# A graph attention kernel whose tiles are packed in the step that compares them, with every later stage one step nearer

## The chip, the cores and the metric

The kernel runs on one NeuronCore of a Trainium2 chip. The metric is the device time of one execution in microseconds, lower is better. The kernel before took 762.37 us (median of 3 runs, 762.05 to 764.35). The engines are called by their short names: PE (TensorE), DVE (VectorE), ACT (ScalarE), POOL (GpSimd) and SP (SyncE, which issues the plain DMAs).

## What is computed

```
h = max(layernorm(x), 0)                      # x: 8192 x 128
wh = (h @ weight) as 8192 x 4 heads x 32
e[i,j,head] = leaky_relu(parent[i,head] + child[j,head], 0.2)   # both are linear in wh
att = softmax over j of where(adj[i,j] > 0, e, -9e15)           # adj: 8192 x 8192 f32, about 4 ones a row
out = x + sum_j att[i,j,head] * wh[j,head]
```

The adjacency matrix is 8192 x 8192 floats, 268 MB, and holds some 33,000 ones. The kernel has to read all of it, and does little with all but a few of its elements.

## The kernel before

**Prologue.** The layer norm, the projection and the staging of a table of 8193 rows (132 floats each: `wh` and the child logits) in HBM. While it runs, the first four tiles of `adj` are loaded, and DVE compares tiles 0 and 1. It ends at about 53 us; the last piece of the table lands at 69 us, and only then can POOL gather from it.

**The tiles.** `adj` is walked in 64 tiles of 128 rows x 8192 columns (4 MB), each in four chunks of 2048 columns (1 MB). `adj_ring` holds two tiles, eight chunks. SP issues the load of chunk q of tile t + 2 when chunk q of tile t has been read (`load_tile`, L412): by ACT's `Sign` (L557) for its chunks, by DVE's `is_gt` (L750) for DVE's. The chunks go in the order 0, 1, 2, 3.

**The stages of a tile**, all at fixed distances, since one `step(i, r)` is written out for each engine and every engine runs its own list of instructions in order:

- compare (step t): the chunk becomes a bf16 0/1 matrix `edge`. ACT takes chunks 0 and 2 in two passes (`take_sign` L557, `keep_positive` L563), DVE chunks 1 and 3 in one (`convert`, L750).
- pack (`PACKED` = 1, step t + 1): PE turns the 8192 bits of a row into 1024 words (`begin_words` L1253, then `pack` L1264, four 512-column matmuls a chunk) in a PSUM buffer, of which there are two.
- search (`LISTED` = 2): DVE finds the words that are not zero (`find_words` L792), splits them into column numbers (`index`, L853), counts the edges of rows with more than 5 (L815), and PE (`sum_begin` L1273, `record_edges` L1280) and ACT (`keep_begin` L603, `keep_record` L607) turn that into a list of surplus edges shared by the tile. POOL then issues six gathers (five at L511, and at L518 a sixth, which holds the surplus edges).
- take (`TAKING` = 3): DVE reads the record (`take_surplus` L825) and makes the index of the sixth gather (L831). `take_surplus` is the first instruction of DVE's step; a step is counted from its start here.
- attend (`ATTENDED` = 4): DVE waits for the gathers, starting with the sixth (`spread_child_out` L877), and makes the softmax with help of ACT (`exponentials` L616) and PE (`return_child` L1287, `send_shares` L1293); `multiply` (L949, L953) is its last work of the step.
- sum (`SUMMED`, `KEPT` = 5): PE adds up (`add_up` L1300 to L1304), ACT writes the result into `x_all` (L620). SP sends the first three quarters of the results out only behind its last load of `adj` (L438).

DVE's list in one step mixes the search of one tile with the attention of another, operation by operation. Its first chunk stands behind `make_shares`, its second behind `sum_edge_share`. PE's list is: `return_child`, `add_up`, `begin_words`, chunk 0, `sum_begin`, chunk 1, `send_shares`, chunks 2 and 3, `record_edges`. After the steps 0 to 63 two more (`LISTED`) run without a tile to compare, and then tiles 62 and 63 are attended to by hand.

## Time and profile before

| | before |
|---|---|
| median of 3 runs | 762.37 us (762.05 to 764.35) |
| the profiled execution | 763.06 us, of which 761.2 us span |
| busy: DVE, PE, ACT, POOL | 89%, 74%, 72%, 62% of the span |
| DMA | 299.09 MB, 90.1% of 16 engines' span for the plain queue, 6.5% for the gathers |
| mean granted clock of PE | 0.838 |
| chain that ended last | DMA 55%, DVE 17%, PE 10%, waiting to issue 8%, POOL 6% |

The profile is one execution. Its "busy" shares are means over stages with different limits, the clock is in parts of full speed (2.4 GHz; half is 1.2 GHz), and the chain is the work that released the last instruction, followed backwards.

### The profile page before, as it was taken

The page shows a single profiled execution, that of the slowest core. Times are in us where ns is not written, and L with a number is a line of the kernel's source. Part 1 is how long each engine was busy: PE and PEld are TensorE (multiplying, and loading weights), DVE is VectorE, ACT ScalarE, POOL GpSimd, SP SyncE. Part 2 cuts the span into 40 slices and gives each one's busy share as a digit, 9 for nine tenths or more (in the row PEclk, how much of TensorE's full clock was granted, in tenths as well). Part 3 has the DMA queues.
Part 4 walks back from the last instruction along what each step waited for, and adds up shares of the span by engine and source line. Part 5 has one row for each costly group of instructions (what it writes and reads, how often), then busy time and mean ns, then how long its engine had stood idle before and what let it go on. Part 6 is the DMA issues. An engine that isn't in the chain of part 4 may idle for free.

```text
span 761.2 us, 12836 instructions
## 1 busy us (share of the span) xinstructions
PE 561.0 (74%) x2756; PEld 369.0 (48%) x2757; DVE 678.3 (89%) x2804; ACT 546.3 (72%) x663; POOL 472.1 (62%) x397
## 2 busy tenths in 40 slices
PE   1886678776887777787687777877787768767765
PEld 1762345543555555554454453554454445444444
DVE  8957699989999999989889989898989989988983
ACT  2857677778677887778877777778777877887810
POOL 3002677777777777766766666666656765666662
PEclk9996698889888888878879889879887887888987
DMA  8999899999999999999999999999999999999931
GB/s 316 427 419 425 354 408 415 412 413 416 415 413 415 414 416 412 414 413 416 415 414 415 416 415 415 413 416 416 415 414 415 416 414 415 416 414 415 391 95 26
DMA packets 53315, 299.09 MB, mean 393 GB/s; under 512 B 11071, under 2 KB 12735, under 8 KB 20530
## 3 DMA queue, kind: packets, MB, share of 16 engines
q1 hardware_dynamic: 41010, 281.36, 90.1%
q0 software_dynamic: 12288, 17.55, 6.5%
q8 instruction: 5, 0.08, 0.0%
q14 instruction: 12, 0.10, 0.0%
HBM read 298.78 MB, written 8.52 MB: 404 GB/s over the span
## 4 chain that ended last, share of the span: by engine, by line
DMA 55%; DVE 17%; PE 10%; issue 8%; POOL 6%; ACT 3%; POOLq 0%; SPq 0%; DVEq 0%; ACTq 0%
DMA adj_ring<-in_adj_dram 45%; DMA near_all<-table,edge_index 7%; POOL near_all L511 6%; DVE edge L750 4%; PE summed L1303 3%; PE words L1264 3%; DMA table<-near_all 2%; DVE found L792 2%; ACT edge L557 2%; DVE stats L708 2%; PE words L1253 1%; DVE work L739 1%; DMA x_all<-in_x_dram 1%; PE words L1226 1%; DVE work L949 1%
## 5 line engine op out<-in xcount | busy, mean ns | idle before, releaser
L511 POOL DMA_INDIRECT near_all<-table,index x320 | 400.1, 1250 | 254.4 <-issue 223.6
L1264 PE MATMUL words<-edge,eye_bits 128*128 128x512 bf16 x1024 | 274.2, 407 | 0.0
L557 ACT ACTIVATE edge<-adj_ring 128x2048 bf16<-128x2048 f32 x124 | 236.4, 1906 | 31.7 <-DMA adj_ring<-in_adj_dram 27.1
L563 ACT ACTIVATE edge<-edge 128x2048 bf16<-128x2048 bf16 x124 | 236.9, 1910 | 3.9
L750 DVE TENSOR_SCALAR edge<-adj_ring 128x2048 bf16<-128x2048 f32 x132 | 163.6, 1241 | 23.0 <-DMA adj_ring<-in_adj_dram 21.2
L1264 PEld LDWEIGHTS words<-edge,eye_bits 128*128 128x128 bf16 x1024 | 101.3, 113 | 131.6 <-issue 52.4
L1287 PE MATMUL small<-child_more,work 128*128 128x44 f32 x128 | 29.0, 318 | 160.5 <-DVE work L883 160.5
L1303 PE MATMUL summed<-work,eye 128*128 128x128 f32 x640 | 125.6, 369 | 1.0 <-DVE work L953 1.0
L1303 PEld LDWEIGHTS summed<-work,eye 128*128 128x128 f32 x640 | 117.2, 277 | 1.2 <-DVE work L953 1.2
L1287 PEld LDWEIGHTS small<-child_more,work 128*128 128x128 f32 x128 | 22.5, 221 | 164.7 <-DVE child_more L877 164.7
L792 DVE MAX8 found<-words 128x8 int32<-128x256 f32 x256 | 90.9, 417 | 4.8 <-PE words L1264 4.6
L518 POOL DMA_INDIRECT near_all<-table,edge_index x64 | 65.2, 1019 | 20.3 <-issue 20.3
L616 ACT ACTIVATE expd<-logit 128x64 f32<-128x64 f32 x64 | 16.4, 256 | 67.9 <-DVE logit L918 67.0
L603 ACT ACTIVATE carried<-small 128x1 f32<-128x1 f32 x64 | 11.0, 171 | 70.8 <-PE small L1273 70.8
L1253 PE MATMUL words<-pos_row,pos_weight 64*128 64x512 bf16 x128 | 55.4, 527 | 0.7 <-ACT parent L576 0.7
L949 DVE TENSOR_TENSOR work<-near_all,share 128x640 f32<-128x640 f32 x64 | 52.2, 816 | 0.0
L1273 PEld LDWEIGHTS small<-found,before 128*128 128x128 f32 x128 | 26.3, 214 | 26.8 <-DVE used L815 15.8
L1300 PE MATMUL summed<-x_all,eye 128*128 (+1 forms) x128 | 37.4, 382 | 0.0
L1304 PE MATMUL summed<-work 128*128 128x128 f32 x128 | 37.0, 388 | 0.0
L1304 PEld LDWEIGHTS summed<-work 128*128 128x128 f32 x128 | 31.9, 305 | 0.0
L1293 PEld LDWEIGHTS small<-share,work 128*128 128x128 f32 x128 | 24.1, 196 | 13.2 <-DVE share L932 5.1
L1280 PEld LDWEIGHTS small<-carried,work 128*128 128x128 f32 x128 | 24.4, 196 | 11.6 <-DVE work L870 3.2
(104 smaller groups left out, 780.2 us busy)
## 6 DMA issues: line engine op xcount, KB each, us to landing
adj_ring<-in_adj_dram SPq DMA_DIRECT2D x256, 1024.0 KB, 17.7
near_all<-table,index POOLq DMA_INDIRECT x320, 5.7
table<-near_all SPq DMA_DIRECT2D x4, 1056.0 KB, 11.8
x_all<-in_x_dram SPq DMA_DIRECT2D x4, 1024.0 KB, 10.9
out_dram<-x_all SPq DMA_DIRECT2D x3, 1024.0 KB, 18.1
near_all<-table,edge_index POOLq DMA_INDIRECT x64, 5.5
out_dram<-x_all SPq DMA_DIRECT2D x1, 512.0 KB, 23.1
out_dram<-x_all SPq DMA_DIRECT2D x1, 256.0 KB, 2.2
```

The lines of the kernel that those rows point to most:

```text
L511: pool.indirect_dma_start(near[k][:, s, :], None, table, bass.IndirectOffsetOnAxis(ap=index[k][:, s:s + 1].bitcast(U32), axis=0), bounds_c ...
L518: pool.indirect_dma_start(near[k][:, OWN, :], None, table, bass.IndirectOffsetOnAxis(ap=edge_index[k][:].bitcast(U32), axis=0), bounds_che ...
L557: nc.scalar.activation(edge[b][:, q * CHUNK:(q + 1) * CHUNK], adj_ring[:, b * CHUNKS + q, :], ACT.Sign) \
L563: nc.scalar.activation(edge[b][:, q * CHUNK:(q + 1) * CHUNK], edge[b][:, q * CHUNK:(q + 1) * CHUNK], ACT.Relu).then_inc(edges_by_scalar, 1)
L750: nc.vector.tensor_scalar(edge[b][:, q * CHUNK:(q + 1) * CHUNK], adj_ring[:, s, :], 0.0, None, ALU.is_gt).then_inc(edges_by_vector, 1)
L792: done = nc.vector.max(words_found[b][:, 8 * f:8 * f + 8], words[b][:, f * QUARTER:(f + 1) * QUARTER])
L949: nc.vector.tensor_tensor(product[b][:, 0:OWN, :].rearrange("p s (h f) -> p s h f", h=H), near[k][:, 0:OWN, 0:D].rearrange("p s (h f) -> p ...
L1253: nc.tensor.matmul(words[b][:, h * BANK:(h + 1) * BANK], pos_weight[:], pos_row[:, h * BANK:(h + 1) * BANK], start=True, stop=False)
L1264: done = nc.tensor.matmul(words[b][:, h * BANK:(h + 1) * BANK], eye_bits[:, c, :], edge[b][:, at:at + BANK], start=False, stop=(c == BITS ...
L1287: nc.tensor.matmul(child_back[k % 2], to_row[k], child_more[k % 2][:].rearrange("p s h -> p (s h)"), start=True, stop=True).then_inc(child ...
L1303: nc.tensor.matmul(summed[b][:, 0:D], eye[:], product[b][:, s, :], start=False, stop=False)
L1304: nc.tensor.matmul(summed[b][:, 0:D], to_row[k], product[b][:, OWN, :], start=False, stop=True) \
```

## The change

The comparing chunks are dealt out anew: ACT takes chunks 0 and 1, DVE chunks 2 and 3. A tile is packed in the step in which it is compared, searched one step on (before: two), taken two on (three), attended three on (four) and summed four on (five).

So that this fits, the lists of the engines are reordered. DVE compares its first chunk behind `split_codes` and so ahead of `sum_exps`, `join_codes`, `invert_sums`, `make_index` and `make_shares`, and `add_logits` moves ahead of `find_words`. ACT does `exponentials` and `keep_begin` between the two passes over its second chunk. PE packs in the order 0, 2, 1, 3, with `send_shares` ahead of chunk 2 and `record_edges` ahead of chunk 3. At the start, where nothing can be attended before the table is gathered from, no tile is attended in steps 0 to 4, tile 0 in step 5, and two tiles each in steps 6 (1 and 2) and 7 (3 and 4), the first of them by `attend_alone`. From step 8 on the distance is three. Behind the last tile one step less is run, because `LISTED` is 1.

```diff
@@ -43,12 +43,13 @@
     DH = D // H
     TILES = N // P
     LISTS = 4
-    PACKED = 1
-    LISTED = 2
-    TAKING = 3
-    ATTENDED = 4
-    SUMMED = 5
-    KEPT = 5
+    LISTED = 1
+    TAKING = 2
+    ATTENDED = 3
+    SUMMED = 4
+    FIRST_STEP = 5
+    DOUBLE_STEPS = (6, 7)
+    AT_STEP = {5: 0, 6: 2, 7: 4}
     PIECES = 4
     SET = TILES // PIECES
     GROUP = 4
@@ -63,8 +64,8 @@
     BITS = N // WORDS
     POS_BITS = 10
     assert WORDS == 1 << POS_BITS and D == P and POS_BITS + BITS < 24
-    VECTOR_CHUNKS = (1, 3)
-    SCALAR_CHUNKS = (0, 2)
+    VECTOR_CHUNKS = (2, 3)
+    SCALAR_CHUNKS = (0, 1)
     PER_CHUNK = CHUNK // WORDS
     TURN = WORDS // P
     TURNS = SET // TURN
@@ -348,6 +349,27 @@
 
             return LISTS * i + r - lag, (r - lag) % LISTS, i + (r - lag) // LISTS
 
+        def catches_up(i, r):
+            return isinstance(i, int) and LISTS * i + r in DOUBLE_STEPS
+
+        def attends(i, r):
+            t, k, n = at(i, r, ATTENDED)
+            if isinstance(i, int) and LISTS * i + r < FIRST_STEP:
+                return -1, k, n
+            if isinstance(i, int) and LISTS * i + r < 2 * LISTS:
+                t = AT_STEP[LISTS * i + r]
+                return t, t % LISTS, t // LISTS
+            return t, k, n
+
+        def follows(i, r):
+            t, k, n = at(i, r, SUMMED)
+            if isinstance(i, int) and LISTS * i + r <= FIRST_STEP:
+                return -1, k, n
+            if isinstance(i, int) and LISTS * i + r < 2 * LISTS:
+                t = AT_STEP[LISTS * i + r] - 1
+                return t, t % LISTS, t // LISTS
+            return t, k, n
+
         def is_early(t):
             return isinstance(t, int) and t < EARLY
 
@@ -622,18 +644,22 @@
 
             def step(i, r):
                 now, nk, n = at(i, r)
-                attended, ak, _ = at(i, r, ATTENDED)
+                attended, ak, _ = attends(i, r)
                 listed, fk, _ = at(i, r, LISTED)
-                kept, sk, _ = at(i, r, KEPT)
+                kept, sk, _ = follows(i, r)
+                if catches_up(i, r):
+                    exponentials(attended - 1, 1 - ak % 2)
+                    keep_out(kept - 1, 1 - sk % 2)
                 converting = is_tile(now) and not (isinstance(now, int) and now < 2)
                 for q in SCALAR_CHUNKS:
                     if converting:
                         take_sign(now, nk % 2, 2 * n + nk // 2, q)
+                    if q == SCALAR_CHUNKS[1] and is_tile(attended):
+                        exponentials(attended, ak % 2)
+                    if q == SCALAR_CHUNKS[1] and is_tile(listed):
+                        keep_begin(listed, fk % 2)
+                    if converting:
                         keep_positive(now, nk % 2, q)
-                    if q == SCALAR_CHUNKS[0] and is_tile(attended):
-                        exponentials(attended, ak % 2)
-                    if q == SCALAR_CHUNKS[0] and is_tile(listed):
-                        keep_begin(listed, fk % 2)
                 if is_tile(listed):
                     keep_record(listed, fk)
                     keep_ends(listed, fk % 2)
@@ -955,29 +981,47 @@
                                         share_edge[b][:].unsqueeze(2).to_broadcast([P, H, DH]), ALU.mult) \
                     .then_inc(product_made, 1)
 
+            def attend_alone(t, k):
+                b = k % 2
+                spread_child_out(t, k, t // LISTS)
+                make_to_row(t, k)
+                add_logits(t, k, t // LISTS)
+                add_more_logits(t, b)
+                leak_logits(t, b)
+                mask_logits(t, k)
+                find_max(t, b)
+                shift_logits(t, b)
+                sum_exps(t, b)
+                invert_sums(t, b)
+                make_shares(t, b)
+                pick_shares(t, k)
+                sum_edge_share(t, b)
+                multiply(t, k)
+
             def step(i, r):
 
 
                 t, k, n = at(i, r)
                 listed, fk, _ = at(i, r, LISTED)
                 taken_of, tk, _ = at(i, r, TAKING)
-                attended, ak, before = at(i, r, ATTENDED)
+                attended, ak, before = attends(i, r)
                 b, fb = k % 2, fk % 2
                 converting = is_tile(t) and not (isinstance(t, int) and t < 2)
                 finding, taking, attending = is_tile(listed), is_tile(taken_of), is_tile(attended)
                 if taking:
                     take_surplus(taken_of, tk)
+                    if catches_up(i, r):
+                        make_edge_index(taken_of, tk)
+                        attend_alone(attended - 1, (ak - 1) % LISTS)
                 if attending:
                     spread_child_out(attended, ak, before)
-                if taking:
+                if taking and not catches_up(i, r):
                     make_edge_index(taken_of, tk)
                 if attending:
                     make_to_row(attended, ak)
+                    add_logits(attended, ak, before)
                 if finding:
                     find_words(listed, fb)
-                if attending:
-                    add_logits(attended, ak, before)
-                if finding:
                     find_codes(listed, fb)
                 if attending:
                     add_more_logits(attended, ak % 2)
@@ -1002,6 +1046,8 @@
                     place_lone(listed, fb)
                 if finding:
                     split_codes(listed, fb, fk)
+                if converting:
+                    convert(t, b, 2 * n + k // 2, VECTOR_CHUNKS[0:1])
                 if attending:
                     sum_exps(attended, ak % 2)
                 if finding:
@@ -1012,8 +1058,6 @@
                     make_index(listed, fk)
                 if attending:
                     make_shares(attended, ak % 2)
-                if converting:
-                    convert(t, b, 2 * n + k // 2, VECTOR_CHUNKS[0:1])
                 if finding:
                     carry_more(listed, fb, fk)
                     compare_ends(listed, fb)
@@ -1305,10 +1349,14 @@
                     .then_inc(tile_summed, 1)
 
             def step(i, r):
-                packed, nk, _ = at(i, r, PACKED)
+                packed, nk, _ = at(i, r)
                 listed, fk, _ = at(i, r, LISTED)
-                attended, ak, _ = at(i, r, ATTENDED)
-                added, dk, _ = at(i, r, SUMMED)
+                attended, ak, _ = attends(i, r)
+                added, dk, _ = follows(i, r)
+                if catches_up(i, r):
+                    return_child(attended - 1, (ak - 1) % LISTS)
+                    add_up(added - 1, (dk - 1) % LISTS)
+                    send_shares(attended - 1, (ak - 1) % LISTS)
                 if is_tile(attended):
                     return_child(attended, ak)
                 if is_tile(added):
@@ -1318,14 +1366,15 @@
                     pack(packed, nk % 2, (0,))
                 if is_tile(listed):
                     sum_begin(listed, fk % 2)
-                if is_tile(packed):
-                    pack(packed, nk % 2, (1,))
                 if is_tile(attended):
                     send_shares(attended, ak)
                 if is_tile(packed):
-                    pack(packed, nk % 2, (2, 3))
+                    pack(packed, nk % 2, (2,))
+                    pack(packed, nk % 2, (1,))
                 if is_tile(listed):
                     record_edges(listed, fk)
+                if is_tile(packed):
+                    pack(packed, nk % 2, (3,))
 
             pe.wait_ge(masks_made, 3)
             pe.wait_ge(orders_made, 2)
```

## Rows read from the trace of the kernel before

**Rows 1.** The page, part 6: the sixth gather, its count, median us from issue to landing.

```profile
near_all<-table,edge_index POOLq DMA_INDIRECT x64, 5.5
```

**Rows 2.** Windows: stretch, length, busy by engine, granted clock, DMA share, GB/s.

```profile
83.00:93.00 10.00, 8.46 (x26) 3.78 (x26) 9.51 (x39) 4.51 (x7) 5.96 (x5) 0.58 0.79 296
...
281.00:391.00 110.00, 84.10 (x409) 57.71 (x410) 101.91 (x424) 85.56 (x96) 76.60 (x64) 0.82 1.02 415
```

**Rows 3.** Loads of `adj_ring` issued at 90:95 and 330:400: us from issue to landing.

```profile
DMA to landing us min/median/max: 5.3/7.5/8.6
...
DMA to landing us min/median/max: 17.1/19.3/20.7
```

**Rows 4.** Timeline: start and length (us) of `take_surplus` in steps 5, 6, 23, 63, 64, 65.

```profile
93.09 0.23 DVE L825 SCALAR_TENSOR_TENSOR chosen<-slot_of,edge_record 128x11 f32<-128x11 f32 x1
...
102.86 0.22 DVE L825 SCALAR_TENSOR_TENSOR chosen<-slot_of,edge_record 128x11 f32<-128x11 f32 x1
...
281.14 0.23 DVE L825 SCALAR_TENSOR_TENSOR chosen<-slot_of,edge_record 128x11 f32<-128x11 f32 x1
...
713.61 0.22 DVE L825 SCALAR_TENSOR_TENSOR chosen<-slot_of,edge_record 128x11 f32<-128x11 f32 x1
...
724.00 0.22 DVE L825 SCALAR_TENSOR_TENSOR chosen<-slot_of,edge_record 128x11 f32<-128x11 f32 x1
...
733.28 0.23 DVE L825 SCALAR_TENSOR_TENSOR chosen<-slot_of,edge_record 128x11 f32<-128x11 f32 x1 [0.50 <-ACT edge_record L607]
```

**Rows 5.** Timeline of ACT at the end of one step of the middle.

```profile
246.45 0.17 ACT L603 ACTIVATE carried<-small 128x1 f32<-128x1 f32 x1 [1.32 <-PE small L1273]
...
250.27 0.16 ACT L607 ACTIVATE edge_record<-small 128x13 f32<-128x13 f32 x1
```

**Rows 6.** Timeline: `make_shares`, `send_shares`, two packed chunks and `pick_shares` of one step.

```profile
98.64 0.23 DVE L932 TENSOR_TENSOR share<-expd,exp_inv 128x64 f32<-128x64 f32 x1
...
98.92 0.42 PE L1293 MATMUL small<-share,work 128*128 128x44 f32 x2
...
99.16 1.90 PE L1264 MATMUL words<-edge,eye_bits 128*128 128x512 bf16 x8
...
100.25 0.25 DVE L937 SCALAR_TENSOR_TENSOR share_more<-slot_of,edge_record,small 128x44 f32<-128x44 f32 x1
```

**Rows 7.** Timeline: from a step's attention to its index, and to POOL's gathers.

```profile
312.49 0.26 DVE L877 SCALAR_TENSOR_TENSOR child_more<-slot_of,edge_record,near_all 128x44 f32<-128x44 f32 x1
...
317.77 0.16 DVE L853 TENSOR_SCALAR index<-code_or 128x16 int32<-128x16 int32 x1
...
318.96 1.34 POOL L511 DMA_INDIRECT near_all<-table,index  x1 [1.83 <-issue]
...
326.60 1.03 POOL L518 DMA_INDIRECT near_all<-table,edge_index  x1 [0.30 <-issue]
```

**Rows 8.** Timeline of steps 2 and 3, ahead of any attention.

```profile
57.01 1.91 ACT L557 ACTIVATE edge<-adj_ring 128x2048 bf16<-128x2048 f32 x1 [4.50 <-PE words L1264]
57.07 1.43 DVE L792 MAX8 found<-words 128x8 int32<-128x256 f32 x4 [4.64 <-PE words L1264]
...
61.82 5.28 PE L1264 MATMUL words<-edge,eye_bits 128*128 128x512 bf16 x12
...
62.27 1.23 DVE L750 TENSOR_SCALAR edge<-adj_ring 128x2048 bf16<-128x2048 f32 x1
...
67.38 0.18 ACT L607 ACTIVATE edge_record<-small 128x13 f32<-128x13 f32 x1 [1.46 <-PE small L1280]
```

**Rows 9.** Timeline: DVE's wait for the first tile's gather, in step 4.

```profile
83.38 0.27 DVE L877 SCALAR_TENSOR_TENSOR child_more<-slot_of,edge_record,near_all 128x44 f32<-128x44 f32 x1 [5.00 <-DMA near_all<-table,edge_index]
```

**Rows 10.** Timeline: the last tile attended alone, its first and last instruction.

```profile
749.14 0.27 DVE L877 SCALAR_TENSOR_TENSOR child_more<-slot_of,edge_record,near_all 128x44 f32<-128x44 f32 x1 [0.91 <-DMA near_all<-table,edge_index]
...
754.53 0.28 DVE L953 TENSOR_TENSOR work<-near_all,share_edge 128x128 f32<-128x128 f32 x1
```

**Rows 11.** Timeline of SP: the results sent out behind the last load.

```profile
702.92 54.23 SPq L438 DMA_DIRECT2D out_dram<-x_all  x9
```

## The prediction

> **What bounds the kernel now.** I read the page for the shares, then the windows for the DMA share by stage, then the starts of `take_surplus`, which give every step's length, and last single steps in the timeline.
>
> The middle is bound by the stream of `adj`: at 281 to 391 us the DMA share is 1.02 at 415 GB/s [rows 2], a chunk lands 19.3 us after its issue [rows 3], so nearly the whole ring is queued, and steps 23 to 63 take (713.61 - 281.14) / 40 = 10.81 us each [rows 4]. But the engines are close behind. Steps 5 to 23 take (281.14 - 93.09) / 18 = 10.45 us [rows 4]; in them the queue only fills, from landings of 7.5 us [rows 3] on. So the engines' pace is 10.45, the stream's 10.81, and a lead of 0.36 us a step is all there is. The shortest step in the rows is 102.86 - 93.09 = 9.77 us [rows 4]. The stream has one hole, at 83 to 93 us (share 0.79 [rows 2]), when DVE waits 5.00 us in step 4 for tile 0's gather [rows 9].
>
> The end is latency: step 64 starts at 724.00, step 65 at 733.28 [rows 4], and 27.9 us later the span of 761.2 is over.
>
> **The change, part by part.** No byte and no operation on the data is removed. Four things move.
>
> *(a) The end.* The step that searches tile 63 is now step 64 and not 65: 733.28 - 724.00 = 9.3 us less [rows 4]. `add_logits` ahead of `find_words` gives back 0.2, so the end is 28.1 us behind the start of step 64.
>
> *(b) A step of the middle.* DVE's list is as long as before, but two covers go. `pick_shares` comes 1.38 us behind the end of `make_shares` [rows 6], because a 1.2 us chunk stands between; PE's `send_shares` ends at 99.34, 0.47 us behind it [rows 6]. Without the chunk, `carry_more` and `compare_ends` cover part of that, and some 0.3 us are waited. `add_logits` no longer fills the gap between `find_words` and `find_codes`: 0.1. So DVE needs 9.77 + 0.4 = 10.15 us.
>
> ACT and PE close a loop that is new: relu of chunk 1, pack of chunk 1, `record_edges`, `keep_record`, next step. Four passes of 1.94 and two small ones are 8.1 us; four matmuls at full clock about 1.0 (eight take 1.90 [rows 6]); record and copy 0.5: 9.6 to 9.9, hidden under DVE's 10.15. At half clock a chunk costs 4 x 0.44 = 1.76 [rows 8], so that a half-clock stretch on chunks 2 and 1 makes the step about 11.6; one at the step's start costs nothing, while before it did (ACT waits 1.32 us for `sum_begin`, and its two passes then end only at the record, 3.8 us on [rows 5]).
>
> The gathers are a second loop. From `spread_child_out` to the end of `index` it is 317.93 - 312.49 = 5.44 us, then 1.03 until POOL starts, 7.64 until it issues the sixth gather [rows 7], 5.5 until that lands [rows 1]: 19.6 us, for which there were two steps, thus 9.8 each. The chunk ahead of `make_index` adds 1.15, `add_logits` 0.1, and there are still two steps: 20.85 / 2 = 10.4 us. This is the nearest bound from below.
>
> I take 10.6: 10.4, and 0.2 for a half-clock stretch that falls on the two chunks in about every sixth step (1.2 us each). That is a choice; the ends are 10.4 (none) and 11.6 (every step), and it lies near the lower one because half clock comes now mostly behind PE's gap at the start of a step, and that gap becomes short.
>
> *(c) The first steps.* Before, ACT starts on tile 2 at 57.0 and DVE at 62.3 [rows 8], with only tile 0 searched. Now tile 0 is searched in step 1 and holds both engines ahead of tile 2. The search is as it was, from 57.07 to the record at 67.38, less chunk 3 of PE (1.76 of 5.28 us [rows 8]): step 2 starts at 65.6 and not at 57. PE then packs chunk 3, so the next search starts at 67.4. From there: DVE's first chunk after 4.8 us (5.2 before [rows 8], less what now stands behind it), its 1.2, PE's chunks 2 and 1 (1.9 or 3.5), the record 0.3: step 3 starts at 77.4 if half clock. Such a step is 9.3 to 11.6 us; with 10.5, step 5 starts at 98.5, against 93.09 [rows 4]. The 5.00 us of step 4 [rows 9] are saved, and this is within it. Loads for tile 4 are issued 9 us later, when the queue behind the table is running dry: a new hole in the stream.
>
> *(d) The double steps.* One tile attended alone costs 754.81 - 749.14 = 5.7 us where DVE does nothing else [rows 10]; I take 6. Nothing hides it, since DVE's own list is the bound there. Step 5 takes 10.4, steps 6 and 7 take 16.4 each: step 8 starts at 98.5 + 43.2 = 141.7, say 142. Before it started at about 93.1 + 3 x 10.4 = 124. The gathers are early enough: POOL has tile 4's sixth at about 123.
>
> **The sum.** The engines: step 64 starts at 142 + 56 x 10.6 = 735.6. The stream: step 8's last chunk is read at 151.2, so that tile 10's last load is issued then; it lands 5.3 us later (the least in the rows [rows 3]), and 53 tiles follow at 10.81: 729.4. A compare (1.2 us) and `multiply` (1.0) later step 64 starts, at 731.5. The later one counts: 735.6 + 28.1 = 763.7 us of span, against 761.2. The same execution has 763.06 - 761.2 = 1.9 around it, thus 765.6; the median is 0.7 below the profiled execution: 765. In short: 9.3 us gained at the end, 18 lost by step 8, of which the engines win back part, as they ran ahead of the stream before. The results sent behind the last load (SP, 702.92 on [rows 11]) share the queue with the last chunks before; with a short queue they no longer do, which is in the sum.
>
> A rule speaks against any gain: the Trainium skill (Perfetto Trace Analysis, "Identifying the Most-Contended Engine") says that kernels improve, in general, by improving the engine that is contended most. Here that is the DMA queue [rows 2], which the change doesn't relieve; by that rule the time would stay at 762.4, and the trace agrees for the middle, not for the 28 us behind the last load.
>
> **The rivals.**
>
> 1. *The stream stays the bound.* The step is at 10.4 or 10.5 and the engines catch up with it: step 64 at 731.5, span 759.6, time 761 (757 to 764). For it: DVE's own 10.15. Against: the gather loop, and that 56 steps have to win 0.1 each. Chance 0.2.
> 2. *The start is hidden.* If steps 2 to 7 cost no more than the ring of eight chunks can hide (step 8 by 133 or sooner), the stream ends when it did and the 9.3 us come out whole: 762.4 - 9.3 = 753 (750 to 757). For it: the ring holds 21 us of stream, and the 5.00 us wait goes. Against: at step 5 the queue is short already (7.5 us [rows 3]), so there is little in it. Chance 0.18.
> 3. *PE's clock on the new loop.* PE now waits for `make_shares` in the middle of its step, from about 5.3 to 7.1 us, and packs chunks 2, 1 and 3 behind that gap. If the clock falls behind it in half the steps, the step is 11.0: step 64 at 758, time 787 (775 to 795), much slower. It decides from one such step in three. For it: in this trace the half-clock stretches follow gaps of 2 to 3 us (0.82 mean clock [rows 2]). Against: the new gap is shorter. Chance 0.17. The Trainium skill (TensorE: Matmul & The Clock Gate, "HAM oscillation — how this bites in real kernels") tells of the clock falling with every idle gap of a loop; taken for every step, that is the 11.6 of (b).
>
> **How the numbers follow.** The forecast, the engines' line with steps of 10.5 to 10.75 and step 8 at 138 to 146, has 0.45 and its own range 759 to 774. All over, 754 to 779 leaves out half of rival 2 and two thirds of rival 3. A measurement of this kernel can tell 0.3%, 2.3 us. Faster than 760.1: rival 2 and 0.45 of rival 1, 0.27. Within 760.1 to 764.7: 0.55 of rival 1 and a fourth of the forecast, 0.22. Slower: the rest, 0.51.
>
> **What would show it.** In the profile after: step 2's `take_surplus` at 65.6, step 5's at 98.5, step 8's at 142; a stretch of DMA share well under 1 between 69 and 140 us; steps of 10.6 with `spread_child_out` waiting for the sixth gather and `pick_shares` for PE; landings that stay far below 19 us; step 64 at 735, and 28 us behind it the end. I am wrong if step 8 comes by 133, or if PE's `record_edges` and not the gather releases the steps of the middle, which is rival 3.

## The result: 10% slower, and the profile after

The changed kernel takes 839.58 us (median of 4 runs, 837.33 to 840.78) against 763.26 us beside it: 1.1004 times as long, 95% interval 1.0986 to 1.1022. The forecast was 765 us, in a range of 754 to 779. "Slower" was right; the size, 76 us where 2 to 3 had been forecast, was missed by far.

The page of the changed kernel, parts 1 to 4 and 6, has these lines:

```profile
span 837.8 us, 12845 instructions
...
PE 606.2 (72%) x2709; PEld 351.6 (42%) x2757; DVE 689.3 (82%) x2804; ACT 536.1 (64%) x663; POOL 453.3 (54%) x397
...
PEclk9987888778777887777778877787788777877887
...
DVE 49%; PE 39%; issue 8%; ACT 2%; DMA 1%; DVEq 0%; POOL 0%; POOLq 0%; SPq 0%; ACTq 0%
...
adj_ring<-in_adj_dram SPq DMA_DIRECT2D x256, 1024.0 KB, 6.3
```

DMA, which made up 55% of the chain before, has 1% of it. A load of `adj` lands after 6.3 us, the median of all; on the page of before it is 17.7, and 19.3 in the middle [rows 3]. So the queue is short, and the stream waits for the engines. PE's matmuls take more time at a mean granted clock of 0.799 against 0.838 (the trace holds 2709 of them, 2756 before).

The starts of `take_surplus` in steps 2, 8 and 64, in the timeline of the changed kernel (rows 4 and 8 are those of before):

```profile
65.25 0.23 DVE L851 SCALAR_TENSOR_TENSOR chosen<-slot_of,edge_record 128x11 f32<-128x11 f32 x1 [2.36 <-ACT edge_record L629]
...
140.27 0.23 DVE L851 SCALAR_TENSOR_TENSOR chosen<-slot_of,edge_record 128x11 f32<-128x11 f32 x1 [0.28 <-ACT edge_record L629]
...
809.52 0.23 DVE L851 SCALAR_TENSOR_TENSOR chosen<-slot_of,edge_record 128x11 f32<-128x11 f32 x1 [0.84 <-ACT edge_record L629]
```

Step 8 comes at 140.3 (forecast 142), and the end is 837.8 - 809.5 = 28.3 us behind step 64 (forecast 28.1). Between them lie 56 steps of (809.52 - 140.27) / 56 = 11.95 us, where I had 10.6. That term alone is 56 x 1.35 = 76 us.

One such step, with all that matters from `make_shares` to the next step's first instruction, in the timeline of the changed kernel (L851 is `take_surplus`, L585 ACT's second pass over chunk 1, L958 `make_shares`, L1337 `send_shares`, L1308 the packing, L1324 `record_edges`, L629 `keep_record`):

```profile
403.33 0.23 DVE L851 SCALAR_TENSOR_TENSOR chosen<-slot_of,edge_record 128x11 f32<-128x11 f32 x1 [0.84 <-ACT edge_record L629]
...
409.25 1.90 ACT L585 ACTIVATE edge<-edge 128x2048 bf16<-128x2048 bf16 x1
...
410.21 0.23 DVE L958 TENSOR_TENSOR share<-expd,exp_inv 128x64 f32<-128x64 f32 x1
...
410.49 0.66 PE L1337 MATMUL small<-share,work 128*128 128x44 f32 x2 [1.93 <-DVE share L958]
...
410.94 3.62 PE L1308 MATMUL words<-edge,eye_bits 128*128 128x512 bf16 x8
...
414.35 0.44 PE L1324 MATMUL small<-carried,work 128*128 128x13 f32 x2
...
414.64 1.81 PE L1308 MATMUL words<-edge,eye_bits 128*128 128x512 bf16 x4
...
414.83 0.18 ACT L629 ACTIVATE edge_record<-small 128x13 f32<-128x13 f32 x1 [3.68 <-PE small L1324]
...
415.05 0.23 DVE L851 SCALAR_TENSOR_TENSOR chosen<-slot_of,edge_record 128x11 f32<-128x11 f32 x1 [1.16 <-ACT edge_record L629]
```

PE waits 1.93 us for the shares, and then packs chunks 2 and 1 in 3.62 us, where eight such matmuls took 1.90 at full clock before [rows 6]. The step is closed by two engines in turn: DVE from `take_surplus` to the end of `make_shares` (403.33 to 410.44, 7.1 us), then PE up to the record and its copy (4.6 us). ACT is not in it: its last pass ends at 411.15, and it then waits 3.68 us for the record. In the chain above DVE has 49%, PE 39% and ACT 2%. The windows of this stretch (length, busy PE, PEld, DVE, ACT, POOL, then granted clock, DMA share, GB/s) show the clock:

```profile
403.30:407.30 4.00, 3.16 (x21) 2.07 (x19) 3.86 (x17) 3.97 (x5) 2.99 (x3) 1.00 0.95 341
407.30:410.60 3.30, 1.27 (x7) 0.80 (x7) 3.25 (x19) 3.30 (x5) 0.99 (x1) 0.82 1.04 407
410.60:414.30 3.70, 3.70 (x10) 1.73 (x11) 2.87 (x7) 0.55 (x1) 2.71 (x2) 0.50 0.99 393
```

PE is busy for 1.27 of 3.3 us, and right behind that the two chunks run at 0.50, which is 1.2 GHz. The same falls on the chunks behind `send_shares` in 55 of the 56 steps from 8 to 63 (more than half of the 4 us from the start of `send_shares` on is at half clock). The steps keep close to one length: those of 28 to 31 are 11.87, 12.07, 11.72 and 12.13 us, and so on to the end.

### The profile page after: what moved, and what is told of

It reads as the page before. It is cut to its first block, busy times and chain, and to the rows that moved or that the text cites. A ratio compares the mean times of both kernels' runs of the same rounds, so it can differ in the third digit from the quotient of the medians.

```text
span 837.8 us, 12845 instructions
## 1 busy us (share of the span) xinstructions
PE 606.2 (72%) x2709; PEld 351.6 (42%) x2757; DVE 689.3 (82%) x2804; ACT 536.1 (64%) x663; POOL 453.3 (54%) x397
## 4 chain that ended last, share of the span: by engine, by line
DVE 49%; PE 39%; issue 8%; ACT 2%; DMA 1%; DVEq 0%; POOL 0%; POOLq 0%; SPq 0%; ACTq 0%
PE words L1308 31%; DVE found L818 11%; DVE edge L776 9%; PE small L1337 4%; DVE codes_left L833 4%; DVE found L837 3%; DVE codes L823 3%; DVE stats L734 1%; DVE share L958 1%; PE small L1324 1%; DVE exp_sum L949 1%; DVE row_max L939 1%; DVE logit L929 1%; DVE logit L944 1%; DVE exp_inv L954 1%
## 5 line engine op out<-in xcount | busy, mean ns | idle before, releaser
L533 POOL DMA_INDIRECT near_all<-table,index x320 | 380.9, 1190 | 350.2 <-issue 303.0
L1308 PE MATMUL words<-edge,eye_bits 128*128 128x512 bf16 x977 | 366.2, 524 | 57.9 <-ACT edge L585 49.5
L585 ACT ACTIVATE edge<-edge 128x2048 bf16<-128x2048 bf16 x124 | 236.3, 1905 | 2.0
L1308 PEld LDWEIGHTS words<-edge,eye_bits 128*128 128x128 bf16 x1024 | 131.0, 142 | 226.3 <-issue 120.1
L629 ACT ACTIVATE edge_record<-small 128x13 f32<-128x13 f32 x64 | 11.7, 183 | 230.6 <-PE small L1324 230.6
L1337 PE MATMUL small<-share,work 128*128 128x44 f32 x128 | 39.2, 408 | 114.9 <-DVE share L958 114.9
L1347 PE MATMUL summed<-work,eye 128*128 128x128 f32 x640 | 85.8, 283 | 1.2 <-DVE work L979 1.2
L1347 PEld LDWEIGHTS summed<-work,eye 128*128 128x128 f32 x640 | 80.2, 200 | 1.4 <-DVE work L979 1.4
L1337 PEld LDWEIGHTS small<-share,work 128*128 128x128 f32 x128 | 29.6, 289 | 120.5 <-DVE share L958 120.3
L540 POOL DMA_INDIRECT near_all<-table,edge_index x64 | 65.6, 1026 | 19.5 <-issue 19.5
L851 DVE SCALAR_TENSOR_TENSOR chosen<-slot_of,edge_record 128x11 f32<-128x11 f32 x64 | 15.1, 236 | 64.4 <-ACT edge_record L629 64.4
L1324 PEld LDWEIGHTS small<-carried,work 128*128 128x128 f32 x128 | 34.8, 273 | 21.4 <-issue 16.8
L1297 PE MATMUL words<-pos_row,pos_weight 64*128 64x512 bf16 x128 | 39.4, 389 | 0.7 <-ACT parent L598 0.7
L963 DVE SCALAR_TENSOR_TENSOR share_more<-slot_of,edge_record,small 128x44 f32<-128x44 f32 x64 | 16.6, 259 | 26.1 <-PE small L1337 25.6
L1317 PE MATMUL small<-found,before 128*128 128x1 f32 x128 | 21.5, 237 | 14.3 <-DVE used L841 14.2
```

The costliest lines, as they stand in the source:

```text
L533: pool.indirect_dma_start(near[k][:, s, :], None, table, bass.IndirectOffsetOnAxis(ap=index[k][:, s:s + 1].bitcast(U32), axis=0), bounds_c ...
L540: pool.indirect_dma_start(near[k][:, OWN, :], None, table, bass.IndirectOffsetOnAxis(ap=edge_index[k][:].bitcast(U32), axis=0), bounds_che ...
L585: nc.scalar.activation(edge[b][:, q * CHUNK:(q + 1) * CHUNK], edge[b][:, q * CHUNK:(q + 1) * CHUNK], ACT.Relu).then_inc(edges_by_scalar, 1)
L1308: done = nc.tensor.matmul(words[b][:, h * BANK:(h + 1) * BANK], eye_bits[:, c, :], edge[b][:, at:at + BANK], start=False, stop=(c == BITS ...
L1317: nc.tensor.matmul(begin_sum, before[:], surplus[b], start=True, stop=True).then_inc(begin_summed, 1)
L1337: nc.tensor.matmul(share_sent[k % 2], to_edge[k], share[k % 2][:, OWN:SLOTS, :].rearrange("p s h -> p (s h)"), start=True, stop=True).then ...
```

## The experiments

The ratios are to the kernel before, run on the same chip beside each experiment. Theory after the result: the changed order is short enough at full clock, and the half clock on chunks 2 and 1 makes it 11.95 us. Rival: the order itself is too long a chain, at any clock.

### 1. Matmuls in the gap

```diff
+            def keep_busy(count):
+                for _ in range(count):
+                    nc.tensor.matmul(small[1][:, 256:512], eye_bits[:, 0, :],
+                                     eye_bits[:, 0:2, :].rearrange("p c j -> p (c j)"), start=True, stop=True)
...
                 if is_tile(attended):
+                    keep_busy(12)
                     send_shares(attended, ak)
```

> The changed kernel with 12 matmuls of 256 columns more in each step with an attended tile, between sum_begin and send_shares; they read constants and write PSUM columns that nobody reads. Clock theory: the steps of 11.95 us of the changed kernel come from the half clock on chunks 2 and 1, which follows PE's idle gap ahead of send_shares; with the gap filled, half clock goes from that place, a step takes 10.3 to 10.8 us, and the time is 760 to 780 us, although PE has more to do. Rival, the order: chunks 2 and 1 and record_edges behind send_shares are too long a chain at any clock; then the step stays over 11.3 us and the time over 800 us, and the added matmuls can only make it longer.

768.63 us, ratio 1.0088 (1.0069 to 1.0107). More work makes the changed kernel 71 us faster. The same stretch of a step, in its timeline (L1343 are the added matmuls):

```profile
421.05 1.47 PE L1343 MATMUL small<-eye_bits 128*128 128x256 bf16 x12
...
423.07 0.22 DVE L958 TENSOR_TENSOR share<-expd,exp_inv 128x64 f32<-128x64 f32 x1
...
423.35 0.42 PE L1337 MATMUL small<-share,work 128*128 128x44 f32 x2 [0.83 <-DVE share L958]
...
423.59 1.90 PE L1308 MATMUL words<-edge,eye_bits 128*128 128x512 bf16 x8
...
426.42 0.23 DVE L851 SCALAR_TENSOR_TENSOR chosen<-slot_of,edge_record 128x11 f32<-128x11 f32 x1
```

The eight matmuls take 1.90 us again, and `take_surplus` waits for nothing; from the start of `make_shares` to it pass 3.35 us and not 4.84. The window at 400 to 600 us has the clock at 1.00 and the stream at its full rate:

```profile
400.00:600.00 200.00, 158.31 (x966) 99.00 (x983) 188.34 (x774) 153.65 (x171) 133.23 (x114) 1.00 1.02 415
```

Steps 8 to 48 take (563.44 - 140.63) / 40 = 10.57 us, in turns of 10.2 and 10.9, and the wait for the sixth gather appears (the waits of this run; who waits, for whom, us, times, longest), which the changed kernel had just once, for 0.9 us:

```profile
DVE child_more L903 <- DMA near_all<-table,edge_index: 18.9, 28, 1.2
```

So the rival is out: the order at full clock makes 10.57 us. The chain that ended last, from the page of this run, has the gathers in it now, and the stream (L533 are the five gathers of a tile):

```profile
DMA 36%; DVE 27%; issue 16%; POOL 10%; PE 7%; ACT 1%; POOLq 1%; DVEq 0%; SPq 0%; ACTq 0%
DMA adj_ring<-in_adj_dram 18%; DMA near_all<-table,edge_index 16%; POOL near_all L533 10%; DVE edge L776 6%; DVE found L818 5%; PE words L1308 3%; DVE codes_left L833 2%; DVE stats L734 2%; DVE found L837 1%; DVE codes L823 1%; DVE work L765 1%; PE summed L1353 1%; DMA x_all<-in_x_dram 1%; PE words L1270 1%; DVE far L869 1%
```

With the 28 waits this says that up to about step 48 the loop of the gathers, which runs over two steps, sets the pace. Behind it the steps are (736.14 - 563.44) / 16 = 10.79 us, the stream's pace, and a load issued at 600 to 690 us lands after 19.3 us: the stream is the bound again.

### 2. The same matmuls in the kernel before

The same `keep_busy(12)`, ahead of `return_child`.

> The kernel before with the same 12 matmuls ahead of return_child, where its own PE gap lies. Both theories: the stream of adj bounds its middle, so the time stays within 3 us of the kernel before though the granted clock rises from 0.84 to over 0.9. If it gets faster by more, the half clock had cost something before too; if slower, the added matmuls have a price of their own, which the first run then holds too.

762.1 us, ratio 0.9994 (0.9985 to 1.0004), with the clock at 0.939. The half clock costs nothing there, because the stream is the bound, and the matmuls have no price of their own there.

### 3. `send_shares` behind chunk 2

```diff
+                if is_tile(packed):
+                    pack(packed, nk % 2, (2,))
                 if is_tile(attended):
                     send_shares(attended, ak)
                 if is_tile(packed):
-                    pack(packed, nk % 2, (2,))
                     pack(packed, nk % 2, (1,))
```

> The changed kernel with send_shares behind chunk 2 instead of ahead of it. Chunk 2 is compared about 0.8 us before the shares are made, so that PE packs in the first half of its gap. Clock theory: the gap gets 1.1 us shorter and less is left behind it (one chunk instead of two ahead of record_edges), a step takes 10.5 to 11.2 us, 770 to 800 us. Rival, the order: pick_shares gets its matmul 0.4 to 1 us later and the two chunks still lie ahead of record_edges; 11.9 us or more, 835 to 850 us.

779.21 us, ratio 1.0222 (1.0205 to 1.0239), clock 0.878; (748.87 - 141.69) / 56 = 10.84 us a step, within what the clock theory expected. With no work added and none left out, this order of three calls gives 60 us of the 76 back. Steps of about 10.3 and of up to 11.7 us are mixed: half clock still comes, but it falls on the stretch behind `send_shares` in 11 of the 56 steps and not in 55, and one chunk less stands between it and the record. The run can't tell how much of the 60 us each of the two gives.

### 4. DVE's first chunk behind `make_shares` again

```diff
-                if converting:
-                    convert(t, b, 2 * n + k // 2, VECTOR_CHUNKS[0:1])
                 if attending:
                     sum_exps(attended, ak % 2)
...
                 if attending:
                     make_shares(attended, ak % 2)
+                if converting:
+                    convert(t, b, 2 * n + k // 2, VECTOR_CHUNKS[0:1])
```

> The changed kernel with DVE's first chunk behind make_shares again, as before the change; the rest as in the changed kernel. Clock theory: the wait of send_shares goes from the middle of the step, and PE waits for chunk 2 instead; the gap is of like length, so half clock still falls on chunks 2 and 1: 11.3 to 12 us a step, 800 to 840 us. Rival, the gathers: the index is made 1.2 us earlier in the step; if the wait for the sixth gather were the bound, the step would fall to 10.4 us or less, 750 to 765 us.

836.69 us, ratio 1.0968 (1.0906 to 1.103), clock 0.798. An index that is made earlier doesn't help: the gathers are not the bound as long as PE's half clock is.

### 5. The same matmuls at another place

```diff
                 wait(pe, words_read, t - 1)
+                for _ in range(12 if not isinstance(t, int) or t >= FIRST_STEP else 0):
+                    nc.tensor.matmul(words[b][:, 0:256], eye_bits[:, 0, :],
+                                     eye_bits[:, 0:2, :].rearrange("p c j -> p (c j)"), start=True, stop=True)
```

> The changed kernel with the same 12 matmuls a step, but ahead of begin_words, where PE is at work anyway, and not in the gap ahead of send_shares. If it is the gap that matters (PE idle right ahead of chunks 2 and 1), half clock stays on these chunks: 11.5 to 12.2 us a step, 815 to 850 us. If the added work alone holds the clock wherever it stands, a step takes 10.4 to 10.8 us, 765 to 780 us, as in the first experiment.

769.28 us (median of 6, 767.49 to 779.96), ratio 1.0077 (1.006 to 1.0093). Of the two outcomes the second came: the half clock goes from most of the steps, though the added work doesn't stand in the gap. So it is not the gap at that place alone. It doesn't go from all of them: the profiled execution is the longest of the six, 779.96 us at a clock of 0.931, with half clock behind `send_shares` in 8 of 56 steps and single steps of up to 12.6 us; the others have clocks of 0.938 to 0.959, where experiment 1 has 0.968.

### 6. How much is needed

`keep_busy(6)` and `keep_busy(2)` in place of 12.

> The changed kernel with 6 matmuls in the gap instead of 12, some 0.7 us of 1.9. Clock theory: some steps have the half clock on chunks 2 and 1 and some not; steps of both kinds, 10.2 to 10.9 and 11.7 to 12.1 us, and a time between the two, 770 to 815 us. Rival (a fixed chain that the 12 matmuls only happened to reorder): as with 12, or as with none.

> The changed kernel with 2 matmuls in the gap, 0.2 us of 1.9. It asks how near to full clock the changed kernel stands. If it is near (6 were as good as 12), some of the steps are freed: 775 to 830 us, with steps of 10.2 to 10.9 and of 11.7 to 12.1 us. If 2 don't matter, all steps stay at 11.7 to 12.1 us, 836 to 842 us. If 2 are enough, 766 to 775 us.

Six give 767.94 us, ratio 1.0096 (1.0065 to 1.0127), as good as twelve. That is below the 770 to 815 us of the clock theory, and it is the time that the rival gave, a chain that the added matmuls only happened to reorder. The trace speaks for the clock even so: single steps of 11.5 to 12.0 us are left, and half clock stands behind `send_shares` in 7 of 56. Two give 806.2 us, ratio 1.0544 (1.0475 to 1.0612), with steps of both kinds, as expected for a kernel that stands near full clock; a time in between is one that the rival of the six has no place for. The windows at 400 to 600 us, for two and for six:

```profile
400.00:600.00 200.00, 153.64 (x724) 87.22 (x738) 174.92 (x719) 140.91 (x158) 122.83 (x106) 0.85 1.00 392
```

```profile
400.00:600.00 200.00, 150.15 (x845) 88.92 (x860) 185.81 (x764) 152.27 (x168) 132.20 (x113) 0.97 1.02 415
```

| matmuls added | step, mean of 8 to 63 in the profiled execution | time | ratio |
|---|---|---|---|
| 0 | 11.95 us | 839.58 us | 1.1004 |
| 2 | 11.42 | 806.2 | 1.0544 |
| 6 | 10.68 | 767.94 | 1.0096 |
| 12 | 10.63 | 768.63 | 1.0088 |

Up to six, more added matmuls mean fewer slow steps; from six to twelve nothing more is gained.

### 7. `record_edges` ahead of chunk 1

```diff
                     pack(packed, nk % 2, (2,))
-                    pack(packed, nk % 2, (1,))
                 if is_tile(listed):
                     record_edges(listed, fk)
                 if is_tile(packed):
-                    pack(packed, nk % 2, (3,))
+                    pack(packed, nk % 2, (1, 3))
```

> The changed kernel, without added work, with record_edges ahead of chunk 1 instead of behind it. It asks which of PE's results sets the slow step. If only the record behind chunk 1 does, the step falls to 10.5 to 11.2 us, 765 to 800 us. If the three chunks behind send_shares do as a whole (at half clock 5.3 us, and find_words waits for their end), DVE's wait goes from take_surplus to find_words, the step stays at 11.6 to 12.1 us and the time over 815 us.

836.99 us, ratio 1.0976 (1.0957 to 1.0996), clock 0.804. In its waits, DVE waits at `find_words` for the packing now (91.7 us in all, and 1.0 at `take_surplus`):

```profile
DVE found L818 <- PE words L1308: 91.7, 56, 4.6
```

In the changed kernel it was the other way round:

```profile
DVE chosen L851 <- ACT edge_record L629: 64.4, 62, 2.4
...
DVE found L818 <- PE words L1308: 25.1, 32, 4.6
```

So it is not one result of PE that comes late. All that PE has to do between the shares and the next search is too long at half clock, and taking one wait away brings the next.

### 8. What is left at full clock: the start

With the clock mended the changed kernel is still 0.9% slower, though from step 64 on it takes 765.3 - 736.1 = 29.2 us, and before it was 761.2 - 724.0 = 37.2. The next runs take the 12 matmuls and mend the start. First, one step more of lead in steps 1 to 5:

```diff
+        def compares(i, r):
+            now, nk, n = at(i, r)
+            if isinstance(i, int) and LISTS * i + r <= 6:
+                s = LISTS * i + r
+                now = s + 1 if 1 <= s <= 5 else -1
+                return now, now % LISTS, now // LISTS
+            return now, nk, n
...
-                now, nk, n = at(i, r)
+                now, nk, n = compares(i, r)
...
-                t, k, n = at(i, r)
+                t, k, n = compares(i, r)
```

> The kernel of the first experiment (12 matmuls in the gap) with another start: in steps 1 to 5 ACT and DVE compare tiles 2 to 6, one step ahead, and none in step 6; from step 7 on as changed. Theory of the start: what is left against the kernel before, 7 us, is the hole in the stream at the start (loads for tile 4 come 8 us later, and the double steps delay the loads of steps 6 and 7), which the 9 us at the end don't pay for. With the loads of steps 1 to 5 one step earlier the DMA share at 66 to 99 us rises from 0.93 to about 1, step 8 comes at 134 to 138 us instead of 140.6, and the time is 755 to 762 us. Rival: the engines' line (56 steps behind step 8) is the bound, not the stream; then the time falls only by what step 8 comes earlier, 2 to 5 us: 764 to 767 us.

765.62 us, ratio 1.0038 (1.0016 to 1.0059): 3 us gained. The 755 to 762 us of the theory of the start are missed, and the time lies where the rival had it, 764 to 767, though its ground, the engines' line as the bound, isn't what the trace shows: the loads issued at 600 to 690 us land after 20.2 us, so the stream is the bound at the end. Step 8 comes at 135.5, as expected. The windows at 66 to 99 and 99 to 145 us, in experiment 1 and here:

```profile
66.00:99.00 33.00, 18.88 (x68) 7.49 (x68) 26.05 (x88) 25.51 (x23) 25.24 (x22) 0.84 0.93 366
99.00:145.00 46.00, 35.17 (x193) 24.17 (x196) 38.51 (x159) 28.33 (x33) 22.54 (x21) 0.85 0.90 334
```

```profile
66.00:99.00 33.00, 19.75 (x82) 8.57 (x82) 28.95 (x106) 30.15 (x28) 25.36 (x22) 0.86 1.02 415
99.00:145.00 46.00, 37.13 (x201) 25.45 (x204) 37.45 (x159) 19.23 (x27) 24.11 (x22) 0.84 0.85 324
```

The first hole in the stream is shut, and the second, at the double steps, gets deeper (324 GB/s and not 334). Then, with one double step instead of two:

```diff
-    FIRST_STEP = 5
-    DOUBLE_STEPS = (6, 7)
-    AT_STEP = {5: 0, 6: 2, 7: 4}
+    FIRST_STEP = 4
+    DOUBLE_STEPS = (6,)
+    AT_STEP = {4: 0, 5: 1, 6: 3, 7: 4}
```

> The early start with 12 matmuls in the gap, and tile 0 attended in step 4 and tile 1 in step 5, so that only step 6 attends two tiles (2 and 3) and step 7 has its one (4). Theory of the start: what is left is the hole in the stream while two double steps run (DMA share 0.85 at 99 to 145 us). With one double step, step 8 comes at 127 to 131 us instead of 135.5, the share at 99 to 145 us rises over 0.92, and the time falls by 3 to 6 us, to 757 to 762 us. Rival: the engines' line from step 8 on is the bound; as it starts 5 us sooner too, that gives the same sign, but the landings of adj then stay under 12 us to the end instead of rising to 19.

762.45 us, ratio 0.9992 (0.997 to 1.0014), at the upper end of what was expected. Step 8 comes at 129.9, the share at 99 to 145 us is 0.94, and a load lands after 19.3 us at 500 to 600 us: the stream is the bound at the end, as before the change. With the second kernel of experiment 9 this is the best form of the change that was run, and it is as fast as the kernel before, not faster. Its 12 runs lie between 756.6 and 765.4 us, those of the kernel before within 3.3 us.

### 9. The index first

Twice DVE's first chunk was put behind `make_index` and `make_shares` (as in experiment 4) together with the early start: once with 8 matmuls of zeros behind `send_shares` and two double steps, and once with the 12 ahead of it and one double step.

```diff
+                if is_tile(packed) and is_tile(attended):
+                    keep_busy(nk % 2, 8)      # into words[b], with weights of zero, start=False
```

> The early start, DVE's first chunk behind make_shares and make_index (so the index is 1.2 us earlier and send_shares too), and 8 matmuls of zeros, added to the words being packed, in PE's gap, which now lies behind send_shares. Theory: the two bounds of the full-clock step are the gathers (10.55 us in the first experiment) and DVE's list (10.15); with the index first the gathers ask for 9.9, and a step takes 10.0 to 10.3 us until the stream is the bound: 752 to 759 us, below both kernels. Rival: half clock comes back, since the gap is in another place; steps over 10.8 us, over 765 us.

> The same, with DVE's first chunk behind make_index and make_shares, and the 12 matmuls ahead of send_shares. Theory of the full-clock step: the sixth gather asks for 10.55 us in the changed order (steps of 10.2 and 10.9 by turns), and without the chunk ahead of make_index only for 9.9; the step is then 10.0 to 10.3 us until the queue of loads is full, with no wait for the gather, and the time 755 to 760 us. Rival: the clock falls again (steps over 11 us), over 765 us.

The first took 766.75 us, ratio 1.0061 (1.0044 to 1.0077), and its profiled execution, the longest of five at 775.83 us, has single steps of 11.4 to 13.1 us and a clock of 0.929: the rival, half clock, came in part. The second took 763.01 us, ratio 0.9994 (0.9973 to 1.0015). Its steps 18 to 40 are (468.40 - 239.42) / 22 = 10.41 us, below experiment 1's 10.57 but over the 10.3 expected; it still waits 9.3 us in all for the sixth gather. A larger wait is new, 24.4 us in all for ACT's `exponentials`, where experiment 1 has 1.9: the chunk that had covered it is gone from that place.

```profile
DVE exp_sum L957 <- ACT expd L646: 24.4, 38, 2.2
```

Both missed the time I expected. In the second the stream sets the end (steps 48 to 63 take 10.88 us, loads issued at 500 to 600 us land after 19.7 us), so a shorter step gains nothing.

## Why the prediction was wrong

**The step that failed** is the last choice in (b), "I take 10.6: 10.4, and 0.2 for a half-clock stretch that falls on the two chunks in about every sixth step". It falls on them in 55 of 56 steps, and the steps take 11.95 us. The reason that I gave, that half clock comes mostly behind PE's gap at the start of a step, was read off the old order. Nor was half clock as rare as that: in the kernel before, 50 of the 56 steps from 8 to 63 have half clock somewhere. It fell for the most part on `add_up` and `begin_words` and cost nothing (experiment 2); now it falls on the chain that closes the step. The mean time of one matmul on the two pages shows the move, first before (L1303 adds up, L1264 packs), then after (L1347 and L1308):

```profile
L1303 PE MATMUL summed<-work,eye 128*128 128x128 f32 x640 | 125.6, 369 | 1.0 <-DVE work L953 1.0
L1264 PE MATMUL words<-edge,eye_bits 128*128 128x512 bf16 x1024 | 274.2, 407 | 0.0
...
L1347 PE MATMUL summed<-work,eye 128*128 128x128 f32 x640 | 85.8, 283 | 1.2 <-DVE work L979 1.2
L1308 PE MATMUL words<-edge,eye_bits 128*128 128x512 bf16 x977 | 366.2, 524 | 57.9 <-ACT edge L585 49.5
```

**The end of 11.6** that (b) names for half clock in every step is near 11.95, but in part by luck. It is worked out from a loop through ACT's four passes, and that loop isn't the one that binds: ACT waits 3.68 us for the record. The loop that does is DVE's 7.1 us to the end of `make_shares` and PE's 4.6 behind it, which (b) has only as a wait of some 0.3 us for `pick_shares`.

**Rival 3** was the right mechanism, with the wait for `make_shares` and the chunks behind it, and had 0.17. The sign that was named for it came too: DVE waits for the record at 62 of its 64 `take_surplus`. It was priced with half clock in half of the steps (11.0 us, 787 us) and its range ended at 795. With 11.6 in every step its own working gives 142 + 56 x 11.6 + 28.1 = 820 us. The bound stood in the text, and neither the rival nor the range reached to it.

**The clock in each turn.** The granted clock is 0.50 behind the gap in the step shown, and half clock stands at that place in 55 of 56. The Trainium skill (TensorE: Matmul & The Clock Gate, "HAM oscillation — how this bites in real kernels") tells of a loop whose clock falls in each turn, there behind a wait for a DMA. The trace agrees on the falling in each turn; the wait here is for DVE's shares. I had cited it and given the case of every step no chance of its own.

**What held.** (a) The end: 28.3 us behind step 64, forecast 28.1. (c) The start: step 2 at 65.3 (65.6), step 5 at 96.1 (98.5), with a hole in the stream; experiment 8 shows that the hole has its price, 3 us for each of the two parts mended. (d) The double steps take 15.5 and 16.1 us, forecast 16.4. That step 8 comes at 140.3, so near to 142, is in part luck: step 5 comes 2.4 us sooner than forecast and then takes 12.55 us, not 10.4. The gather loop: 10.57 at full clock, forecast 10.4. The sum with the right step is 140.3 + 56 x 11.95 + 28.3 = 837.8, the span. And experiment 1, which is the changed order at full clock, takes 768.6 us, against 765; but there, too, the account holds only up to step 48, as behind it the stream sets the step.

**Rivals 1 and 2** didn't come true: the stream was not the bound of the changed kernel (it was again with the clock mended, from step 48 on), and step 8 came at 140. What I called the order's own length, 10.15 us for DVE, was never seen alone, as the gathers set the step once the clock didn't.

**Open.** That half clock on the chunks makes the slow step is shown; what makes the clock fall just there isn't. Twelve matmuls ahead of `begin_words` do nearly as well as twelve in the gap, so the gap alone isn't the answer. Nor is it settled what sets the 9 us between runs of the last kernel of experiment 8; the four quickest executions of the second kernel of experiment 9 (758.4 to 760.7 us) have mean clocks of 0.972 to 0.977 and the slowest (766.4 us) 0.957, but one quick one (761.1 us) has 0.964.

## What to carry to other kernels

When a reorder puts PE's idle time right ahead of the matmuls that close a loop, price them at both clocks and take the pair of cases as two forecasts, not as a mean. Here the loop stayed in the slow one from end to end; with two matmuls more, or one call moved, it went to and fro. A cheap test is to add matmuls whose results nobody reads: if the kernel gets faster and the granted clock of the stretch rises, it was the clock, and then moving one call (experiment 3) may get most of it for nothing. And a pipeline that is one stage shorter pays at the end only if its first steps don't starve the stream, which had only 0.36 us a step to win it back.

## What the runs showed that I had not expected

- The changed kernel got 71 us faster, 8%, by 12 matmuls of 256 columns more in each step (about 1.5 us of PE), with the granted clock from 0.80 to 0.97; six do the same, two do 33 us.
- The half clock came back in every one of 56 steps: the changed kernel never left the slow rhythm (steps of 11.7 to 12.2 us), and a kernel with six matmuls more had only single slow steps.
- The same matmuls changed nothing where the stream was the bound (0.9994), so a mean clock of 0.84 says nothing about its price. What counts is on which instructions the half clock falls: 0.838 before cost nothing, 0.799 after cost 71 us of the 76.
